# A ring of four for weighed rows, counts in registers, and an earlier copy of the record offset, in a graph-attention kernel

### What is the reference?

```python
h_src = h[src]
h_dst = h[dst]
alpha = jnp.einsum('ehd,hd->eh', h_src, a_src) + jnp.einsum('ehd,hd->eh', h_dst, a_dst)
enc = jax.nn.relu(edge_attr @ edge_W.T + edge_b).reshape(-1, H, D)
alpha = alpha + jnp.sum(enc * h_dst, axis=-1)
alpha = jnp.where(alpha >= 0, alpha, 0.2 * alpha)
amax = jax.ops.segment_max(alpha, dst, num_segments=n)
ex = jnp.exp(alpha - amax[dst])
denom = jax.ops.segment_sum(ex, dst, num_segments=n)
attn = ex / jnp.maximum(denom[dst], 1e-10)
out = jax.ops.segment_sum(h_src * attn[..., None], dst, num_segments=n)
return out.reshape(n, H * D) + bias
```

### What was edited?

`msg` gets four buffers, so that `weigh` of group k waits for the collection of group k-4 where it waited for k-2. VectorE keeps the counts of a tile (groups before it, its own groups, those of the next, gathered rows) in four registers across the turns of its loop; the loads of the counts to come are issued behind `weigh` of group 1, and `info` has one more column so that the load two tiles on has something to read. In ACT's tile the waits and the copy `stage(t + 2, b)` stand ahead of `turned(t + 1, 1 - b)`, where they stood behind it.

```diff
+MR = 4
-        info = sb("info", [P, NT, 6], I32)
+        info = sb("info", [P, NT + 1, 6], I32)
...
-            msg = sb("msg", [P, 2, GS, C], ctx=ed)
+            msg = sb("msg", [P, MR, GS, C], ctx=ed)
...
-                                mm = pe.matmul(AC[:, 0:C], ident[:], msg[:, k % 2, s, :],
+                                mm = pe.matmul(AC[:, 0:C], ident[:], msg[:, k % MR, s, :],
...
                         def tile(t, b):
+                            if not (is_last(t) or is_at(t, NT - 2)):
+                                after(act, ld_rec[b], 8 * (t - b) + 16)
+                                after(act, ld_hd[b], 8 * (t - b) + 16)
+                                stage(t + 2, b)
                             if not is_last(t):
                                 if not is_at(t, 0):
                                     after(act, z_ready, groups_before(act, t))
                                 turned(t + 1, 1 - b)
-                            if not (is_last(t) or is_at(t, NT - 2)):
-                                after(act, ld_rec[b], 8 * (t - b) + 16)
-                                after(act, ld_hd[b], 8 * (t - b) + 16)
-                                stage(t + 2, b)
                             after(act, al_ready, t + 1)
...
                         def weigh(b, k, before):
-                            if k > 1:
-                                after(v, acc_done, before + k - 1)
+                            if k >= MR:
+                                after(v, acc_done, before + k - MR + 1)
                             s = slice(GS * k, GS * k + GS)
-                            v.tensor_tensor(msg[:, k % 2, :, :].rearrange("p s (h d) -> p s h d", h=HEADS),
+                            v.tensor_tensor(msg[:, k % MR, :, :].rearrange("p s (h d) -> p s h d", h=HEADS),
...
-                        def tile(t, b):
+                        def tile(t, b, known):
                             ch.tile(t)
-                            n, before = groups_of(v, t), 0 if is_at(t, 0) else groups_before(v, t)
+                            before, n, nn, rows = known
                             upto = v.snap(before + n)
...
-                            after(v, ld_h[b], rows_upto(v, t))
+                            after(v, ld_h[b], rows)
...
-                                nn = groups_of(v, t + 1)
...
                             weigh(b, 1, before)
+                            if not is_last(t):
+                                later, rows = groups_of(v, t + 2), rows_upto(v, t + 1)
...
+                            else:
+                                return upto, nn, later, rows
...
-                        steps(v, NT, tile)
+                        held = [v.alloc_register(name) for name in ("before", "now", "next", "rows")]
+
+                        def hold(known):
+                            for reg, value in zip(held, known):
+                                v.reg_mov(reg, value)
+
+                        def holding():
+                            most = (GMAX * NT, GMAX, GMAX, 16 * CAP * (NT // 2 + 1))
+                            return tuple(v.snap(reg, min_val=low, max_val=high)
+                                         for reg, low, high in zip(held, (0, 2, 2, 16), most))
+
+                        known = (0, n0, groups_of(v, 1), rows_upto(v, 0))
+                        for t in range(2):
+                            known = tile(t, t, known)
+                        hold(known)
+                        with loop(v, 1, (NT - 1) // 2) as i:
+                            known = holding()
+                            for b in range(2):
+                                known = tile(2 * i + b, b, known)
+                            hold(known)
+                        tile(NT - 1, 0, holding())
```

More of the change, by code:

```diff
@@ L641, in _ @@
                         v.wait_ge(dmax_ready, 1)
+                        ch.step(v.memset(info[:, NT, :], GMAX))
                         slots, groups, lead, run = (small[:, i, 0:NT] for i in (0, 1, 2, 3))
                         upto = small[:, 4, 0:NT]
-                        gi = info[:, :, 0]
+                        gi = info[:, 0:NT, 0]
                         ch.run(v.tensor_scalar(slots, dmax[:], float(GS + 1), float(CAP), ALU.max, ALU.min))
@@ L650, in _ @@
                         ch.run(v.scalar_tensor_tensor(out=lead, in0=groups, scalar=float(GS), in1=slots, op0=ALU.mult, op1=ALU.subtract))
-                        ch.run(v.tensor_copy(info[:, :, 3], lead))
+                        ch.run(v.tensor_copy(info[:, 0:NT, 3], lead))
                         ch.run(v.tensor_tensor_scan(run, ones[:, 0:NT], groups, 0.0, ALU.mult, ALU.add))
                         ch.run(v.tensor_tensor(run, run, groups, ALU.subtract))
-                        ch.run(v.tensor_copy(info[:, :, 1], run))
+                        ch.run(v.tensor_copy(info[:, 0:NT, 1], run))
                         ch.run(v.tensor_scalar(slots, slots, 16.0, None, ALU.mult))
@@ L657, in _ @@
                             ch.run(v.tensor_tensor_scan(run[:, b:NT:2], ones[:, b:NT:2], slots[:, b:NT:2], 0.0, ALU.mult, ALU.add))
-                        ch.run(v.tensor_copy(info[:, :, 2], run))
+                        ch.run(v.tensor_copy(info[:, 0:NT, 2], run))
                         ch.run(v.tensor_scalar(groups, dmax[:], float(SO - 1 - CAP), 0.0, ALU.add, ALU.max))
-                        ch.run(v.tensor_copy(info[:, :, 4], groups))
-                        ch.run(v.tensor_scalar(info[:, :, 4], info[:, :, 4], 3, None, ALU.logical_shift_right))
-                        ch.run(v.tensor_copy(groups, info[:, :, 4]))
+                        ch.run(v.tensor_copy(info[:, 0:NT, 4], groups))
+                        ch.run(v.tensor_scalar(info[:, 0:NT, 4], info[:, 0:NT, 4], 3, None, ALU.logical_shift_right))
+                        ch.run(v.tensor_copy(groups, info[:, 0:NT, 4]))
                         ch.run(v.tensor_tensor_scan(run, ones[:, 0:NT], groups, 0.0, ALU.mult, ALU.add))
@@ L666, in _ @@
                         ch.run(v.tensor_scalar(run, run, upto[:, 0:1], -1.0, ALU.subtract, ALU.mult))
-                        ch.run(v.tensor_copy(info[:, :, 5], run))
+                        ch.run(v.tensor_copy(info[:, 0:NT, 5], run))
                         ch.run(v.tensor_scalar(groups, dmax[:], float(CAP), None, ALU.is_gt))
```

### What did one profiled run look like?

How to read it: one execution, slowest core, us unless ns; L and a number is a source line. 1 busy time by engine, 2 the same in 40 slices (tenths; PEclk the granted TensorE clock), 3 DMA queues, 4 the chain that set the end, 5 groups by cost and what they waited for, 6 DMA issues and landing times. The chain is left out here.

```text
span 3098.2 us, 34464 instructions
## 1 busy us (share of the span) xinstructions
PE 2210.5 (71%) x8703; PEld 1600.2 (52%) x8704; DVE 1503.1 (49%) x3029; ACT 594.5 (19%) x1505; POOL 1255.0 (41%) x1251
## 2 busy tenths in 40 slices
PE   5996767666666666656666554655459999999996
PEld 3673434344434433433443332544458888888885
DVE  6845766656666555656556544555511121121121
ACT  3641211111111111111111000222222222222221
POOL 5005545555554555555554554145522221222221
PEclk8996777677767777767676766766679999999998
DMA  7323333333333333333332332244322222222224
GB/s 240 146 100 100 109 91 96 95 92 102 102 92 88 91 92 91 90 92 93 95 93 84 91 90 73 80 148 129 113 78 62 59 39 62 61 35 62 63 37 106
DMA packets 159745, 283.81 MB, mean 92 GB/s; under 512 B 29162, under 2 KB 118228, under 8 KB 158868
## 3 DMA queue, kind: packets, MB, share of 16 engines
q0 software_dynamic: 71312, 179.36, 22.8%
q1 hardware_dynamic: 80012, 83.93, 8.5%
q10 hardware_dynamic: 8312, 19.39, 1.8%
HBM read 214.44 MB, written 74.53 MB: 93 GB/s over the span
## 5 line engine op out<-in xcount | busy, mean ns | idle before, releaser
L791 POOL DMA_INDIRECT hbuf<-table,recb x847 | 807.1, 953 | 555.8 <-issue 523.0
L852 PE MATMUL psum<-msg,ident 128*128 128x256 f32 x1840 | 527.2, 444 | 335.5 <-DVE msg L1032 217.8
L852 PEld LDWEIGHTS psum<-msg,ident 128*128 128x128 f32 x1840 | 408.7, 227 | 459.6 <-DVE msg L1032 251.6
L1032 DVE TENSOR_TENSOR msg<-hbuf,psum 128x1024 f32<-128x1024 f32 x230 | 279.5, 1215 | 421.4 <-remote 292.6
L1449 POOL DMA_INDIRECT acc<-yo,id_now x104 | 161.5, 1553 | 644.2 <-DVE yo L1722 616.9
L1512 PE MATMUL psum<-f_xT,fw 128*128 128x256 f32 x1664 | 385.5, 391 | 32.0 <-issue 18.4
L1512 PEld LDWEIGHTS psum<-f_xT,fw 128*128 128x128 f32 x1664 | 326.0, 197 | 84.3 <-issue 21.5
L1522 PE MATMUL psum<-fw,hT 128*128 128x256 f32 x1664 | 367.8, 379 | 0.0
L1021 DVE SCALAR_TENSOR_TENSOR prod<-psum,hd 128x1024 f32<-128x1024 f32 x230 | 280.9, 1221 | 159.5 <-PE psum L843 100.1
L1522 PEld LDWEIGHTS psum<-fw,hT 128*128 128x128 f32 x1664 | 312.1, 190 | 40.3
L843 PE MATMUL psum<-ew,recT 128*128 128x512 bf16 x460 | 184.0, 515 | 188.6 <-ACT recT L958 131.3
(11 more groups left out here) (310 smaller groups left out, 2383.0 us busy)
## 6 DMA issues: line engine op xcount, KB each, us to landing
xr<-xs SPq DMA_DIRECT2D x53, 260.0 KB, 2.7
hbuf<-table,recb POOLq DMA_INDIRECT x847
fw<-in_w ACTq DMA_DIRECT2D x12, 1024.0 KB, 7.3
table<-tab SPq DMA_DIRECT2D x49, 136.0 KB
recs<-rec ACTq DMA_DIRECT2D x3, 2216.0 KB
xnd<-xn SPq DMA_DIRECT2D x49, 128.0 KB
xrow<-xnd SPq DMA_DIRECT2D x49, 128.0 KB
q2d<-qsq SPq DMA_DIRECT2D x49, 128.0 KB
```

What stands on the lines that cost most here:

```text
L791: pool.indirect_dma_start(hbuf[:, b, s, :], None, table, bass.IndirectOffsetOnAxis(ap=rec_i[:, b, s, REC // 2 - 1:REC // 2], axis=0)).then ...
L852: mm = pe.matmul(AC[:, 0:C], ident[:], msg[:, k % 2, s, :], start=(k == 0 and s == 0), stop=False, skip_group_check=True)
L1032: v.tensor_tensor(msg[:, k % 2, :, :].rearrange("p s (h d) -> p s h d", h=HEADS), hbuf[:, b, s, 0:C].rearrange("p s (h d) -> p s h d", h=H ...
```

### How long did it take before?

| | |
|---|---|
| median of three executions | 3103.65 us |
| the profiled execution, its own time | 3100.0 us |
| span of its profile | 3098.2 us |
| busy: PE / VectorE / ACT / GpSimd | 71% / 49% / 19% / 41% |
| granted TensorE clock, mean | 0.792 |
| software DMA queue (the gathers), share of 16 engines | 22.8% |

### What happened to the run time?

The kernel now needs 2.8% more time.

The changed kernel took 3200.62 us in the median of 12 executions (3168.73 to 3225.35), against 3108.0 us for the kernel before in 12 executions (3090.79 to 3125.92). The ratio is 1.0275, with a 95% interval of 1.0238 to 1.0312: it is slower. The forecast was 2965 us.

What follows compares the result with a forecast made beforehand. The prediction took each tile of the loop to be bound by a round through GpSimd's gathers; 3103.65 us less 140 us for the early copy, with nothing for ring or loads, gave about 2965 us, range 2890 to 3060 us.

Steps and rivals of the forecast that it cites:

- what shortens GpSimd's stretch should shorten the tile: Loop over 49 tiles: VectorE resumes after GpSimd's last gather, so removing GpSimd's wait before record fetches (202.7 us) shortens tiles.
- Three quarters of 188 us as a gain: GpSimd's record fetches: early copy removes at most 188 us of waiting; some 140 us counted, as PE or VectorE sometimes ends last.
- The ring gives 0 to 1 us a tile: Third weighing: four buffers remove its 2.31 us wait for PE, but VectorE then waits 6.65 us anyway; nothing in the sum.
- The moved loads give nothing: VectorE's tile: moving the count loads gains nothing, since behind them it waits 0.62 us for PE's encoding.
- The way to slower that was named: VectorE's instruction supply: new loop body adds a second stop of about 5 us a tile, 245 us, giving some 3210 us.

### Why was the prediction wrong?

The main cause of the outcome is the early copy of the record offset. The kernel before with this copy alone took 3301.42 us, 6.0% more than the 3117.4 us of the kernel before in the same comparison, and the whole change without it took 3047.57 us, 2.0% less. The copy removes a pause in GpSimd's gathers, and without that pause one of PE's counts (a count is the semaphore that an engine raises when a piece of its work is done) rises later. It is that of the next tile's transposes, for which ACT's turned copy, the first encodings and VectorE's first score wait in turn: it rose 299.6 us behind the transposes' recorded ends in sum over 44 tiles, against 121.7 us over 44 tiles before the change. With the pause put back on GpSimd alone, by one more wait before its record fetch, and ACT's order left as changed, the kernel took 3068.74 us, and the sum was 113.6 us over 46 tiles. With the early copy alone it was 215.1 us over 43 tiles at a larger loss of time, so this one count is not the whole of the cost.

- **VectorE goes on right after GpSimd's last gather, so "what shortens GpSimd's stretch should shorten the tile": this step failed.** The forecast took GpSimd's stretch for the path of the tile, and the 188 us of pause in it for time lost. But the "remote" event that it read the stretch from is one of PE: in the tile that it looked at, the count of PE's collections rose at 1352.62 us, and VectorE's weighing began at 1352.64. All 45 such waits (292.6 us) end within 0.03 us of a rise of that count. The pause did go, by 187.9 us (246.5 to 58.6 us before the record fetches). It was the time in which PE's transposes were counted and the copy of the turned records, the first encodings and the first score could follow. In a tile after the change, the transposes end at 536.51 us by their record, GpSimd issued from 531.99 to 551.70 us without a break, the transposes' count rose at 551.12 us and ACT's copy came at 551.14 us. VectorE's waits before the first score of a tile grew from 88.7 to 360.8 us, and GpSimd's waits before the gathers grew by 305.7 us, more than the 187.9 us won. Not every such wait lasts to the end of the gathers: 14 of the 39 after the change (213 us of the 360.8) ended less than 3 us before it or later, the others earlier. A wait that ends near the end of a run of gathers can be one that the run makes; then a longer run is a risk, and a break in it is worth something.
- **Three quarters of 188 us as a gain: the sign was wrong.** The early copy cost 4.8 to 6.0%: about 147 us on top of the ring and the registers (by the ratios 1.0275 and 0.9803; the times, from different comparisons, are 153 us apart) and some 184 us alone (3301.42 - 3117.4).
- **The ring gives 0 to 1 us a tile: right.** Alone it gave a ratio of 0.9924, about 24 us, or 0.5 us a tile. The wait before the third weighing was swapped for one before a score: VectorE's idle time before both kinds went only from 580.9 to 567.0 us.
- **The moved loads give nothing, since VectorE then waits for PE: too small.** With the ring and the registers and the copy left where it was, the ratio is 0.9803; with the ring alone it is 0.9924. The rest, some 1.2%, is put down to the registers and the later loads, which no run had alone. The operations at the head of the tile fit it: VectorE's idle time before the addition of the mask and that of the gathered scores was 39.9 and 45.3 us before and 11.7 and 11.2 us after, 62.3 us less. The forecast judged by one wait of 0.62 us for PE in one tile.
- **The way to slower that was named** was a second stop in VectorE's supply of instructions, made by the new loop body, at 3210 us. The time came out near that, but not for that reason: the kernel with the new loop body and the old place of the copy is 2% faster than before, and the first stop was no want of instructions but a wait for PE's count. The number agreed by chance.
- **The range** of 2890 to 3060 us and a chance of 0.06 for slower were too sure. They rested on a gap read in one tile, of which the forecast knew only when it ended, and not that it was PE's count that ended it.

What stays open is how a run of GpSimd's transfers holds PE's counts back. That the two go together is on record in all eight traces. In the loop they have 295 bunches of three and more of PE's counts, each bunch over within 0.42 us, and 291 of these begin 1.1 to 5.6 us behind the end of a run of GpSimd's transfers (gaps below 1 us), though such stretches make up less than a fifth of the loop. The counts of ACT and VectorE are not held: in the kernel after, the 43 of them that PE waited for by more than 1.9 us came at most 0.01 us behind their recorded ends. It is not the bytes: with rows half as long the early copy still cost 4.6%, and VectorE still waited 691.9 us before the scores. It is not ACT's own order, by the run with the pause brought back.

In another tile after the change GpSimd's run ended at 1745.84 us. PE's counts of four collections and two encodings, recorded from 1731.13 to 1746.85 us, all rose from 1749.75 to 1750.11 us. One collection alone takes PE 1.9 us (the row of eight passes in this tile), so the matmuls were not all run in those 0.36 us; it is their counts that came together. PE also issued the last three passes of one straight run of matmuls 2.1 to 2.8 us apart, with no semaphore between them (timeline of PE):

```profile
1738.04 1.35 PE L854 MATMUL psum<-msg,ident 128*128 128x256 f32 x5 [0.70 <-DVE msg L1034]
1741.35 0.59 PE L854 MATMUL psum<-msg,ident 128*128 128x256 f32 x1 [1.97 <-issue]
1744.15 0.58 PE L854 MATMUL psum<-msg,ident 128*128 128x256 f32 x1 [2.21 <-issue]
1746.26 0.59 PE L854 MATMUL psum<-msg,ident 128*128 128x256 f32 x1 [1.53 <-issue]
1751.19 1.03 PE L845 MATMUL psum<-ew,recT 128*128 128x512 bf16 x2 [4.34 <-DVE prod L1023]
```

The late issue by itself could be want of instructions. The Trainium skill, page "Runtime: NRT & Kernel Launch", section "Instruction fetch mechanics", says that a taken branch whose target is outside the two blocks of instructions at hand has to wait until a DMA has brought its block. This case's traces do not bear it out as the cause: from 480 to 2000 us the kernel after has no packet on either instruction queue. Before the change, 41 "remote" waits of VectorE, 276.5 us in all before the weighings, lie in a stretch with at most 4 such packets, and they end with PE's count. Whether PE's matmuls, the signals behind them or something else that GpSimd's issue occupies was held up first, no run here tells.

### What carries over to other kernels?

When one engine issues gathers without end and others stop in that time, a wait in the middle of its run need not be lost time: it may be the window in which the others start their next step. Before such a wait is removed, look at what else passes in it. A gap whose releaser is "remote" or an earlier stage is not yet explained: look for the semaphore that rose just before it ended, and for how far that rise is behind the instruction that makes it. If the offsets must be ready early, keep the break on the issuing engine with a wait on the step that has to get through; here one line won back some 4% (3200.62 to 3068.74 us), and leaving the copy where it was nearly 5% (3047.57 us).

### What did the runs show of the hardware?

- GpSimd's indirect gathers went out one per 1.25 us, 0.95 us busy and 0.30 us between, whether a row had 272 or 136 floats (mean 953 and 950 ns).
- PE's counts come late while GpSimd issues such a run, and together behind it: of 295 bunches of three and more counts in the eight traces, 291 began 1.1 to 5.6 us after a run of GpSimd's transfers had ended. In one tile the count of eight transposes rose 14.6 us behind their recorded end, in another six counts rose within 0.36 us. Halving the bytes, from 88 to 55 GB/s, left this as it was: the transposes' count was 296.6 us late in sum, and 299.6 us with whole rows.
- The counts of ACT and VectorE that PE waited for in the kernel after came at most 0.01 us behind their recorded ends.
- A load of a count into a register cost VectorE about 0.7 us where an operation had to follow it: in the tiles looked at it stood idle for 0.85 us before the addition of the gathered scores, and for 0.16 us with the load moved behind a long operation.
